# Mixture-of-experts tail: the rows of experts 40 to 63 are accumulated in DRAM, those of experts 0 to 39 are loaded and added during the expert loop

**Trace summary.** One profiled execution on the slowest core, in us unless ns is written; L12 is line 12 of the kernel. 1 busy time (PEld: TensorE's weight loads), 2 busy tenths in 40 slices (PEclk: granted clock), 3 DMA queues, 4 the chain that ended last, 5 costly groups with the idle time before them and its releaser, 6 DMA issues. The chain is left out here.

```text
span 636.4 us, 10808 instructions
## 1 busy us (share of the span) xinstructions
PE 524.8 (82%) x2660; PEld 402.1 (63%) x2660; DVE 449.8 (71%) x1390; ACT 364.0 (57%) x991; POOL 284.6 (45%) x289
## 2 busy tenths in 40 slices
PE   6965788778899999999989999998821999999600
PEld 4521354445678887778878789987611888888400
DVE  4838987776969789787676585575540688888658
ACT  3969775644879778695656856654410445455200
POOL 1514644435675456664047137017424355655500
PEclk9976598988899999999999999998965999999955
DMA  7313666654532023300982039202195358987395
GB/s 252 92 53 74 196 186 197 172 169 169 171 100 100 19 83 100 99 2 17 308 234 81 2 91 363 86 18 100 70 277 187 95 163 266 289 284 219 107 382 212
DMA packets 88602, 96.74 MB, mean 152 GB/s; under 512 B 7234, under 2 KB 80602, under 8 KB 87530
## 3 DMA queue, kind: packets, MB, share of 16 engines
q1 hardware_dynamic: 77498, 75.66, 39.3%
q0 software_dynamic: 6144, 17.34, 7.4%
q10 hardware_dynamic: 4912, 3.17, 1.8%
HBM read 60.20 MB, written 35.78 MB: 151 GB/s over the span
## 5 line engine op out<-in xcount | busy, mean ns | idle before, releaser
L955 PE MATMUL ps<-big 128*128 128x256 f32 (+6 forms) x1864 | 435.5, 374 | 35.6 <-DVE ps L1453 13.3
L955 PEld LDWEIGHTS ps<-big 128*128 128x128 f32 (+2 forms) x1864 | 301.0, 183 | 124.6 <-DVE ps L1453 30.8
L595 POOL TENSOR_TENSOR big<-big 128x512 f32<-128x512 f32 x64 | 87.1, 1362 | 126.8 <-DVE big L1462 101.9
L630 POOL DMA_INDIRECT dispatched<-big x64 | 62.5, 976 | 82.7 <-DVE big L1658 48.5
L659 POOL DMA_INDIRECT expert_out<-big x64 | 61.4, 959 | 55.7 <-issue 42.4
L845 ACT ACTIVATE big<-big 128x256 f32<-128x256 f32 x128 | 57.9, 502 | 43.9 <-DVE big L1581 43.5
L1570 DVE CUSTOM_DVE_ANT_0 big<-ps,big 128x256 f32<-128x256 f32 x128 | 48.9, 418 | 36.0 <-PE ps L955 33.2
L834 ACT ACTIVATE big<-big 128x256 f32<-128x256 f32 x128 | 63.4, 499 | 2.6 <-DVE big L1570 2.0
L752 ACT ACTIVATE big<-big 128x255 f32<-128x255 f32 x128 | 56.9, 498 | 2.0 <-issue 1.0
L935 ACT ACTIVATE big<-ps 128x256 f32<-128x256 f32 x64 | 24.5, 383 | 40.8 <-PE ps L1315 40.6
L955 PE MATMUL ps<-big,ident 128*128 128x512 f32 x68 | 47.0, 781 | 0.4
(11 more groups left out here) (198 smaller groups left out, 645.0 us busy)
## 6 DMA issues: line engine op xcount, KB each, us to landing
dispatched<-initrec SPq DMA_DIRECT2D x8, 1092.0 KB, 9.0
big<-dispatched SPq DMA_DIRECT2D x32, 273.0 KB
big<-state_rows SPq DMA_DIRECT2D x16, 512.0 KB, 5.4
expert_out<-zeros SPq DMA_DIRECT2D x8, 1024.0 KB, 7.5
big<-in_L_ffn_w_gate SPq DMA_DIRECT2D x32, 256.0 KB, 5.3
big<-in_L_ffn_w_up SPq DMA_DIRECT2D x32, 256.0 KB, 5.6
big<-in_L_ffn_w_down SPq DMA_DIRECT2D x32, 256.0 KB, 5.4
big<-expert_out SPq DMA_DIRECT2D x3, 2048.0 KB, 13.8
```

Source lines behind the costliest of these rows:

```text
L595: pool.tensor_tensor(place, hst[s % 2], c_row(s), ALU.mult).then_inc(prod_done, 1)
L630: pool.indirect_dma_start(xg_dram, bass.IndirectOffsetOnAxis(loc[:, (2 * b + h) % 4, i:i + 1], 0), rec[:, (2 * b + h) % 4, :], None).then_ ...
L955: mm = lambda o, a, b, s, e, **k: pe.matmul(o, a, b, start=s, stop=e, **k)
```

**Old kernel.**

- kernel, median of 3: 641.28 us
- profiled execution: 638.09 us, its span 636.4 us
- TensorE busy over the span: 524.8 us (82%)
- VectorE: 449.8 us (71%)
- ScalarE: 364.0 us (57%)
- GpSimd: 284.6 us (45%)
- mean DMA rate: 152 GB/s
- mean granted TensorE clock: 0.906

**Task.**

```
x = x + tanh(g_xattn[0]) * mamba_scan(ctx, layernorm(x), ...)
x = x + tanh(g_ffn[0])   * ternary_mlp(layernorm(x), ...)
x = x + tanh(g_xattn[1]) * cross_attention(layernorm(x), ctx, mask, ...)
x = x + tanh(g_ffn[1])   * moe(layernorm(x), ...)

def moe(x2):                       # 1024 tokens of 256, E = 64, K = 8, C = 128
    probs = softmax(x2 @ gate_w.T)
    top_w, top_i = top_k(probs, K)
    # the n-th token of expert e goes to row e*C + n of xg; beyond C it is dropped
    h = silu(einsum('ecd,edf->ecf', xg, w_gate)) * einsum('ecd,edf->ecf', xg, w_up)
    y = einsum('ecf,efd->ecd', h, w_down).reshape(E * C, d)
    y_tok = y[loc] * flat_w[:, None]
    return zeros(T, d).at[tok].add(y_tok)      # sum of the 8 experts' rows of a token
```

**Change tried.** A token gets four sum rows in a second DRAM buffer, zeroed ahead. Experts 40 to 63 scatter with `compute_op=ALU.add` into sum row `expert % 4`; two scatters to the same sum row are 4 steps apart, and GpSimd waits for the earlier one. Experts 0 to 39 scatter as before. From step 46 on, ScalarE issues a 1 MB load of `expert_out` rows of one token tile every second step, and VectorE adds one tile's 8 rows and `xres` over two steps, from expert index 48 in its stage on. For experts 40 to 63 ScalarE, not VectorE, evacuates the weighted output, and the destination row needs one operation on VectorE and not three. The weight loads of experts 48 to 63 are issued from step 16 on and not 24. After the loop the four sum rows (4 loads of 1 MB) are added to `xres`, three in one operation each over all tiles and the fourth tile by tile. SBUF places and the split of the loops follow.

```diff
+LATER = 40
+NSUM = 4
-        yk_dram = nc.dram_tensor("expert_out", [T * TOPK + NREC, DM], ...)
+        yk_dram = nc.dram_tensor("expert_out", [T * TOPK + NSUM * P * LATER, DM], ...)
+        ys_dram = nc.dram_tensor("expert_sums", [T * TOPK + NSUM * P + NSUM, DM], ...)
-        yall = v2(big[:, 0:NT * TOPK * DM], NT)
+        yall = v2(big[:, S_END:S_END + NT * TOPK * DM], NT)
+        ysums = v2(big[:, S_END + NT * TOPK * DM:S_END + (TOPK + NSUM) * NT * DM], NSUM)
# SyncE
+            def fill_sums(j):
+                rows = ys_dram[0:T * TOPK, :].rearrange("(p i r) d -> p i (r d)", p=P, r=TOPK)
+                sp.dma_start(rows[:, 4 * j:4 * j + 4, 0:NSUM * DM], zeros...).then_inc(zero_done, 16)
+                if c >= 14:
+                    fill_sums(c - 14)
-            FROM = 24
+            FROM = 16
-            sp.wait_ge(yd_ps, NE)
-            for r in range(4):
-                sp.wait_ge(scattered[r], 16 * (NE // 4))
-            for i, (lo, hi) in enumerate(SUMS):
-                src = yk_dram[lo * P * TOPK:hi * P * TOPK, :].rearrange("(t p k) d -> p t (k d)", p=P, k=TOPK)
-                sp.dma_start(yall[:, lo:hi, :], src).then_inc(yk_ld[i], 16)
+            for a in range(NSUM):
+                sp.wait_ge(yk_ld[a], 32)
+                sp.wait_ge(scattered[a], 16 * (NE // 4))
+                src = ys_dram[0:T * TOPK, :].rearrange("(t p r) d -> p t r d", p=P, r=TOPK)[:, :, a]
+                sp.dma_start(v2(ysums[:, a], NT), src).then_inc(yk_ld[a], 16)
# GpSimd, scatter
+                if later:
+                    pool.indirect_dma_start(ys_dram, bass.IndirectOffsetOnAxis(row[:, r], 0), ysb[:, r, :], None,
+                                            compute_op=ALU.add).then_inc(scattered[r % 4], 16)
+                    return
# ScalarE
+            def weigh(t, r, q, low):
+                if low >= LATER:
+                    act.wait_ge(yd_ps, t + 1)
+                    act.wait_ge(row_done, t + 1)
+                    act.activation(ysb[:, r], bank(6 + r % 2)[:, 0:DM], ACT.Copy, scale=wsl[:, r]).then_inc(ysb_later, 1)
+
+            def load_outputs(t, r, q, low):
+                i = (low - LATER - 6) // 2
+                if low % 2 == 0 and 0 <= i < NT:
+                    if i == 0:
+                        for n in range(4):
+                            act.wait_ge(scattered[n], 16 * (LATER // 4))
+                    if i >= 4:
+                        act.wait_ge(yk_ld[i % 4], 16)
+                    src = yk_dram[i * P * TOPK:(i + 1) * P * TOPK, :].rearrange("(p k) d -> p (k d)", k=TOPK)
+                    act.dma_start(yall[:, i], src).then_inc(yk_ld[i % 4], 16)
-            run_steps(act, NE, 8, [(0, xgT_evac), (1, silu), (2, hT_evac)])
+            run_steps(act, NE, 8, [(0, xgT_evac), (0, load_outputs), (1, silu), (2, hT_evac), (3, weigh)],
+                      cuts=(LATER, LATER + 16))
# VectorE, rows
+                if low >= LATER:
+                    dve.tensor_scalar(row[:, r], xg[:, r, REC - 1:REC], float(r % NSUM + 1), None, ALU.add
+                                      ).then_inc(row_done, 1)
+                    return
# VectorE, weigh
+                if low >= LATER:
+                    return
-            run_steps(dve, NE, 8, [(1, gated), (2, rows), (3, weigh)])
-            for t in range(NT):
-                y = yall[:, t]
-                dve.wait_ge(yk_ld[(t + 1) // 2], 16)
-                link(dve.tensor_tensor(y[:, 0:4 * DM], y[:, 0:4 * DM], y[:, 4 * DM:8 * DM], ALU.add))
+            def outputs(i, half):
+                y = yall[:, i]
+                if half == 0:
+                    dve.wait_ge(yk_ld[i % 4], 16 * (i // 4 + 1))
+                    link(dve.tensor_tensor(y[:, 0:4 * DM], y[:, 0:4 * DM], y[:, 4 * DM:8 * DM], ALU.add))
+                    return
                 link(dve.tensor_tensor(y[:, 0:2 * DM], y[:, 0:2 * DM], y[:, 2 * DM:4 * DM], ALU.add))
                 link(dve.tensor_tensor(y[:, 0:DM], y[:, 0:DM], y[:, DM:2 * DM], ALU.add))
-                dve.scalar_tensor_tensor(out=xres[:, t, :], ...).then_inc(out_done, 1)
+                link(dve.scalar_tensor_tensor(out=xres[:, i, :], ...))
+
+            def add_outputs(t, r, q, low):
+                if low >= LATER + 8:
+                    outputs((low - LATER - 8) // 2, low % 2)
+
+            run_steps(dve, NE, 8, [(1, gated), (2, rows), (2, add_outputs), (3, weigh)], cuts=(LATER, LATER + 16))
+
+            sums = xres[:, :, :].rearrange("p t d -> p (t d)")
+            for a in range(NSUM - 1):
+                dve.wait_ge(yk_ld[a], 48)
+                link(dve.scalar_tensor_tensor(out=sums, in0=ysums[:, a], scalar=tg[:, 3:4], in1=sums, op0=ALU.mult,
+                                              op1=ALU.add))
+            dve.wait_ge(yk_ld[NSUM - 1], 48)
+            for t in range(NT):
+                dve.scalar_tensor_tensor(out=xres[:, t, :], in0=ysums[:, NSUM - 1, t * DM:(t + 1) * DM], scalar=tg[:, 3:4],
+                                         in1=xres[:, t, :], op0=ALU.mult, op1=ALU.add).then_inc(out_done, 1)
```

More of the change, by code:

```diff
@@ L41 @@
 LATE = 2 * NST
-SUMS = ((0, 1), (1, 3), (3, 5), (5, 7), (7, 8))
+LATER = 40
+NSUM = 4
 def wait(eng, sem, value):
@@ L92, in flamingo_kernel @@
         xg_dram = nc.dram_tensor("dispatched", [NREC + T * TOPK, REC], F32, kind="Internal").ap()
-        yk_dram = nc.dram_tensor("expert_out", [T * TOPK + NREC, DM], F32, kind="Internal").ap()
+        yk_dram = nc.dram_tensor("expert_out", [T * TOPK + NSUM * P * LATER, DM], F32, kind="Internal").ap()
+        ys_dram = nc.dram_tensor("expert_sums", [T * TOPK + NSUM * P + NSUM, DM], F32, kind="Internal").ap()
         ident = sbuf("ident", [P, P])
@@ L327, in flamingo_kernel @@
         msc1, msc2, row_done = sem("msc1"), sem("msc2"), sem("row_done")
-        yk_ld = [sem(f"yk_ld{r}") for r in range(5)]
+        yk_ld = [sem(f"yk_ld{r}") for r in range(4)]
+        ysb_later = sem("ysb_later")
         out_done, stored = sem("out_done"), sem("stored")
@@ L441, in fill_rows @@
                              ).then_inc(zero_done, 16)
+            def fill_sums(j):
+                rows = ys_dram[0:T * TOPK, :].rearrange("(p i r) d -> p i (r d)", p=P, r=TOPK)
+                sp.dma_start(rows[:, 4 * j:4 * j + 4, 0:NSUM * DM], zeros[:, :].unsqueeze(1).to_broadcast([P, 4, NSUM * DM])
+                             ).then_inc(zero_done, 16)
             store_rows(0)
@@ L567, in _ @@
             pool.iota(tok8[:, :], [[P * TOPK, NT]], base=-1, channel_multiplier=TOPK, **io).then_inc(consts, 1)
-            pool.iota(empty_row[:, :], [[CAP, NE]], base=T * TOPK + 1, channel_multiplier=1, **io).then_inc(consts, 1)
+            pool.iota(empty_row[:, :], [[NSUM * P, NE]], base=0, channel_multiplier=0, **io).then_inc(consts, 1)
             pool.memset(initrec[:, 0:DM], 0.0).then_inc(consts, 1)
@@ L571, in _ @@
             pool.memset(initrec[:, DM + TOPK:REC - 1], 0.0).then_inc(consts, 1)
-            pool.memset(initrec[:, REC - 1:REC], -1.0).then_inc(consts, 1)
+            pool.iota(initrec[:, REC - 1:REC], [[1, 1]], base=T * TOPK, channel_multiplier=NSUM, **io).then_inc(consts, 1)
             pool.memset(zeros[:, :], 0.0).then_inc(consts, 1)
@@ L651, in _ @@
                     states(k)
-            pool.wait_ge(zero_done, 16 * 8)
+            pool.wait_ge(zero_done, 16 * 10)
             def scatter(t, r, q, low):
@@ L656, in scatter @@
                     pool.wait_ge(scattered[r % 4], 16 * (2 * q + r // 4))
-                pool.wait_ge(ysb_done, t + 1)
+                later = low >= LATER
+                if later:
+                    pool.wait_ge(ysb_later, t - LATER + 1)
+                else:
+                    pool.wait_ge(ysb_done, t + 1)
                 pool.sem_inc(go, 1)
+                if later:
+                    pool.indirect_dma_start(ys_dram, bass.IndirectOffsetOnAxis(row[:, r], 0), ysb[:, r, :], None,
+                                            compute_op=ALU.add).then_inc(scattered[r % 4], 16)
+                    return
                 pool.indirect_dma_start(yk_dram, bass.IndirectOffsetOnAxis(row[:, r], 0), ysb[:, r, :],
                                         None).then_inc(scattered[r % 4], 16)
-            run_steps(pool, NE, 8, [(0, scatter)])
+            run_steps(pool, NE, 8, [(0, scatter)], cuts=(LATER,))
         @block.scalar
@@ L1341, in down @@
                 pe.wait_ge(hT_sb, t + 1)
-                if low >= 2:
+                if low >= LATER + 2:
+                    pe.wait_ge(ysb_later, t - LATER - 1)
+                elif low >= 2:
                     pe.wait_ge(ysb_done, t - 1)
@@ L1348, in _ @@
             pe.wait_ge(ld_pre, 24 * (NSLOT + NMORE))
-            run_steps(pe, NE, 8, [(0, xg_turn), (1, gate_up), (2, h_turn), (3, down)], cuts=(NSLOT + NMORE,))
+            run_steps(pe, NE, 8, [(0, xg_turn), (1, gate_up), (2, h_turn), (3, down)], cuts=(LATER, NSLOT + NMORE))
         @block.vector
@@ L1744, in rows @@
```

(22 more changed lines are left out.)

**After the run.** About level: a run takes 0.49% more time than it did.

The kernel after takes 643.34 us (median of 20 runs, 638.31 to 647.33), the kernel before, beside it, 640.15 us (636.92 to 641.58): the ratio is 1.0049, 95% interval 1.0033 to 1.0064. The forecast was 627 us; the kernel became slower by about 3 us.

What follows compares the result with a forecast made beforehand. TensorE bounds the expert loop and VectorE the stretch after it; VectorE would bound the 16 steps given trees. Tail 21 us less, minus 7 or 8 for loop and landing, gives 14 us less: 627 us, range 617 to 636.

Steps and rivals of the forecast that it cites:

- The direction: Whole kernel: 14 us less, 627 us; chances 0.91 for faster by over 0.2%, 0.02 for within 0.2%, 0.07 for slower.
- 7 us for the first: Expert loop: 16 steps times 0.5 is 8 us more, of which GpSimd's lag behind TensorE gives 1 or 2 us back.
- 20 us (21 less 1 for a slower landing): After the loop: trees and 8 MB leave the tail, removing 21 us; 1 us is put on the accumulating landing.
- DMA should hold: Late loop: DMA share 0.29 without weight loads, 8 MB in 38 us adds 0.5; weight loads end 8 steps earlier.
- The trees on VectorE: 16 loop steps: trees at 1.43 us a step make VectorE the bound at 2.1 to 2.2 us, 8 us more.
- The tail: After the last landing: one 1 MB load (some 5 us), eight additions of at most 0.48 us and the store: about 11 us.
- A reading that did no harm: Tail of the kernel before: first load takes 9.3 us, then eight trees of 2.84 us follow up to 634.2.
- The risk that was named: Sum-row chains of six scatters: at 12 us each, not 2.4 to 3, they end at 632; kernel about 648 us.
- the slower side: Whole kernel: slower outcome, chance 0.07; its strongest way was the accumulating scatter, giving about 648 us.

**Why the prediction was wrong.**

- **The direction.** 627 us was forecast, a gain of 14 us; the kernel after takes 643.34 us against 640.15, ratio 1.0049 (1.0033 to 1.0064). **The main cause is the DMA engines in the last 18 or so expert steps.** The change puts 8 MB of row loads there and makes each scatter cost about 1.08 us of all 16 engines where it cost 0.37 (beside the loads 0.83 against 0.34). They are full from 570 to 600 us (share 1.02 to 1.09), so the records of the next experts, loaded by the same engines, land 7.6 to 11.8 us after their issue, where the loop's first load took 3.0 us, and TensorE waits 11.1 us for them. The two latest would have been in time within 8.8 and 6.3 us of their issue (the landing less TensorE's wait of 3.1 and 3.9 us) and took 11.8 and 10.2. With the loads cut to an eighth and plain scatters the kernel took 628.25 us; cutting the loads alone gave 634.19, plain scatters alone 635.84.

- **The sum by parts, from the profiled executions.** The last scatter is issued at 620.37 us and not at 602.05, 18.3 us later; from there to the end it is 21.8 us (642.2 less 620.37) and not 34.4 (636.4 less 602.05), 12.5 us less. The forecast had 7 us for the first, and for the second 20 us (21 less 1 for a slower landing). It missed by 11 us in the loop and by 7 or 8 us in the tail. With the loads cut and plain scatters the kernel took 628.25 us, near the forecast, but by two misses that nearly cancel: the loop grew by 4.6 us and not 7, and from the issue of the last scatter to the end it was 20.3 us and not some 14.

- **"DMA should hold" is the step that failed.** The prediction took the DMA share without weight loads, 0.29, and added 0.5 for 8 MB in 38 us, so about 0.8. But the 0.29 was read from 590 to 594 us, where the kernel before moved plain scatters and no more records. From 580 to 590 us, with the weights in and the records still coming, its share was 0.57, of which the records took 0.34; with 0.5 more that is above 1 before any accumulation is counted. The accumulation was the second gap: its scatters were counted at the price of plain ones, and no row had another. Worked out from the rows after, the steps of experts 40 to 63 need 24 × 0.83 to 1.08 = 20 to 26 us for scatters and 22 us for the loads (48.2% of 46 us), and the records take 7.7 us (16.8% of 46 us), 50 to 56 us in all; at TensorE's pace these steps last 39 us. Plain scatters (24 × 0.37 = 9 us) bring that to about 39 us, and the loads beside the records still cost time: 635.84 us, against 628.25 with the loads cut too. In the kernel with plain scatters alone the share was 0.86 from 565 to 610 us and TensorE still waited 4.2 us for records, so an average below 1 did not save a transfer that must land within a few steps.

- **The trees on VectorE.** The forecast was 2.1 to 2.2 us a step and 8 us of loop. With the DMA engines relieved a step takes 1.89 us and the last scatter is issued at 606.63 us, 4.6 us later than before, so the mechanism is right and its size was too large. The forecast added up durations that overlap in part: with a tree's work in each step, the gating, the weight and the row held VectorE up for 0.42 us (595.37 to 595.79 us in the trace of that kernel) and not for 0.7. In the kernel as changed it is hidden: with the three additions of each tree left out it takes 643.70 us, no less.

- **GpSimd's issue** was not in the sum. It grows from 0.96 to 1.55 us, from one scatter to the next 1.85 us at least. Plain scatters with a small filling that gives GpSimd a turn of 1.90 us take 636.90 us, against 635.84 without it. So the issue is worth 1 or 2 us here, not clear of noise, and the rest of what the accumulation costs, about 5 us, goes with the DMA engines' time. A turn of 2.3 us, tried with a larger filling, would have bound the loop by itself (646.40 us).

- **The tail.** The forecast was 11 us after the last landing, on the ground that three of the four loads of 1 MB are issued before it and the last takes 5 us. The removal of the eight trees came as forecast. But the stretch behind the last landing is 14.4 us long, and the landing itself comes 7.4 us after the issue, where the forecast had some 3.4. Two of the four loads (issued at 618.59 and 620.58 us) run beside the last scatters; the third is issued at 626.87 us, 0.9 us before the last scatter lands, and the fourth right behind it, so the fourth shares the engines and takes 8.2 us. When all four were held until every scatter had landed, the last scatter landed in 3.9 us at most and the four loads took 14.5 us, 3 us for each MB and not 2.4; the end did not come sooner (645.49 us). The end of this kernel is bound by 4 MB through the DMA engines and by scatters that take their time from the same engines.

- **A reading that did no harm.** The prediction has the first load land after 9.3 us and eight trees follow it. In the trace of the kernel before the first tree starts at 609.30 us; the 9.3 us are those of the second load, of 2 MB, and seven trees follow that. The 32 us from the last landing to the end were read from both ends and stand.

- **The risk that was named** was an accumulating scatter of 12 us, so that each chain of six would bound the loop. GpSimd did wait 8.2 us in all for earlier scatters between 570 and 620 us, and in the kernel whose last loads were held back a scatter landed 8.7 us after its issue in the median from 564 to 620 us. But from 554 to 607 us the chain that ends last runs through the records; the slower side came by contention in the main. No run changed the number of sum rows, so what these waits cost by themselves is not shown.

**What to carry to other kernels.**

Before moving transfers under a busy loop, add up the time of the DMA engines in that stretch, each kind at its own price and queue by queue (a quiet stretch near the end of a loop may already lack one kind, as the records here), and compare it with the stretch at the pace of its bound; then ask which small transfer (here the records of the next experts) has to land within a few steps and shares the engines with the new ones. An accumulating scatter has to be priced by itself, since its bytes look like those of a plain one: here it cost two and a half to three times the DMA time and 0.6 us more of GpSimd. Work that is taken off the tail is gained only as far as the stretch that takes it has room on every engine, the DMA engines among them.

**What the runs showed of the hardware.**

- An accumulating indirect scatter of 128 rows of 1 KB took the 16 DMA engines about 1.08 us, a plain one 0.37 us, in packets of 1 KB and of 4 KB; beside row loads the accumulating one took 0.83 us. With no load beside it the last accumulating one landed within 3.9 us of its issue and the plain one of the kernel before in 2.4 us; with loads of 1 MB beside it an accumulating one landed in 7.4 us and a plain one in 6.2. GpSimd issued them in 1.55 and 0.96 us.
- With row loads of 1 MB in flight on ScalarE's queue, SyncE's record loads of 273 KB landed up to 11.8 us after their issue. The Trainium skill, "DMA: Bandwidth & Descriptors", section "Queues, rings and completion order", says that a DMA engine goes round the queues that have work for it, a packet at a time. That fits what is seen here, a small transfer slowed by large ones on another queue; no run here changed the queue or the size of the packets by itself, so whether turns or plain lack of bandwidth make the most of it stays open.
- TensorE's clock fell after its long waits: in the kernel after it was idle for 3.1 us before 590.77 us, and the granted clock is 0.83 from 590 to 600 us and 0.76 from 600 to 610 us, so part of that time at 1.2 GHz; before 606.79 us it was idle for 3.9 us, and the gate and up matmuls of one expert (four records in the trace) then took 1.71 us of the chain where they took 0.86 at full clock (2.4 GHz). Late records so cost a little more than the wait itself.
- The kernel after scatters more from run to run, 638.31 to 647.33 us in 20 runs against 636.92 to 641.58 before. The kernels with small loads stayed within 3.3 us (631.70 to 634.99 us, and 627.55 to 629.31 us, 4 runs each). Why the full engines make it vary wasn't tried.
